# Two more 128-column warm-up matmuls ahead of cond's product, and cond's second piece on ScalarE's DMA queue

## What was changed

WARM_SHORT, the number of warm-up matmuls of 128 columns between the five of 512 columns and cond's first product, goes from 1 to 3. The DMA of cond's second piece is issued by ScalarE, between the second and the third piece of the first weight block, instead of by SyncE, where it stood third. The products, their order and all waits stay the same.

```diff
-WARM_LONG, WARM_SHORT, WARM_LAST = 5, 1, 2
+WARM_LONG, WARM_SHORT, WARM_LAST = 5, 3, 2
...
             sp.dma_start(cond_norm_sb[:, COND_FIRST[0]], cond_norm_t[:, COND_FIRST[0]]).then_inc(cond_loaded[0], 16)
             sp.dma_start(xt_sb[:, 0, 0, TOK:body_tokens], x_cols[0, :, 0, TOK:body_tokens]).then_inc(xt_first_loaded[1], 16)
-            sp.dma_start(cond_norm_sb[:, COND_FIRST[1]], cond_norm_t[:, COND_FIRST[1]]).then_inc(cond_loaded[1], 16)
             sp.dma_start(xt_sb[:, 0, 1, :], x_cols[0, :, 1, :]).then_inc(xt_loaded, 16)
...
             act.dma_start(xt_sb[:, 0, 0, 0:TOK], x_cols[0, :, 0, 0:TOK]).then_inc(xt_first_loaded[0], 16)
             for n, (k, columns) in enumerate(FIRST_PIECES):
+                if k == 1:
+                    act.dma_start(cond_norm_sb[:, COND_FIRST[1]], cond_norm_t[:, COND_FIRST[1]])\
+                        .then_inc(cond_loaded[1], 16)
                 act.dma_start(up_sb[:, 0, k, columns], up_t[:, 0, k, columns]).then_inc(up_first_loaded[n], 16)
```

## The program it belongs to

```python
scale = cond @ norm_w.T + 1.0
ms = jnp.mean(x * x, axis=-1, keepdims=True)
h = x * (scale[:, None, :] * jax.lax.rsqrt(ms + EPS))
u = h @ up_w.T
val, gate = jnp.split(u, 2, axis=-1)
h = val * jax.nn.gelu(gate, approximate=False)
hq = act_quant(h)        # per row: round(h * 127 / max|h|), scaled back
wq = weight_quant(down_w)  # to -1, 0, 1 times one mean of |down_w|
y = hq @ wq.T
return y + x
```

## Baseline

| | before |
|---|---|
| time, median of 3 runs | 216.17 us (215.06 to 216.48) |
| the profiled execution's own time | 216.51 us |
| its span | 214.7 us |
| TensorE matmuls busy | 210.9 us, 98% of the span |
| VectorE busy | 178.4 us, 83% |
| ScalarE busy | 143.4 us, 67% |
| TensorE's share of the chain that ended last | 98% |

### One profiled run, no edit

The page is one execution under the profiler, slowest core; times in us unless marked ns, Lnnn a source line. Parts: engine busy times, 40 slices in busy tenths (PEclk is TensorE's granted clock), DMA queues, the critical chain, the costliest instruction groups (busy, mean ns, idle before and its releaser), DMA issues.

```text
span 214.7 us, 4160 instructions
## 1 busy us (share of the span) xinstructions
PE 210.9 (98%) x1069; PEld 173.3 (81%) x1069; DVE 178.4 (83%) x392; ACT 143.4 (67%) x204; POOL 24.0 (11%) x122
## 2 busy tenths in 40 slices
PE   8999999999999999999999999999999999999994
PEld 4888888788788888888888888888888888888884
DVE  2489989999898948989599777979779895998884
ACT  4269798998657966369575694667753696745631
POOL 1000221001300050001400023000410005000000
PEclk9999999999999999999999999999999999999999
DMA  5992002876478532964439624695229653254565
GB/s 152 334 416 87 5 0 76 275 166 124 98 257 183 150 87 61 259 156 126 97 98 236 151 104 97 225 202 151 67 41 280 157 147 86 72 86 129 176 108 179
DMA packets 75069, 31.69 MB, mean 148 GB/s; under 512 B 64560, under 2 KB 65712, under 8 KB 74928
## 3 DMA queue, kind: packets, MB, share of 16 engines
q1 hardware_dynamic: 74480, 30.88, 53.5%
q10 hardware_dynamic: 576, 0.66, 0.9%
HBM read 19.47 MB, written 12.06 MB: 147 GB/s over the span
## 4 chain that ended last, share of the span: by engine, by line
PE 98%; DVE 0%; POOL 0%; issue 0%; POOLq 0%
PE gate_ps L486 34%; PE val_ps L486 34%; PE y_ps L513 7%; PE gate_ps L431 3%; PE y_ps L431 3%; PE val_ps L431 3%; PE spare_ps L513 2%; PE setup_ps L513 2%; PE setup_ps L486 2%; PE setup_ps L431 2%; PE y_ps L418 1%; PE spare_ps L486 1%; PE spare_ps L431 1%; PE val_ps L599 0%; PE val_ps L584 0%; PE spare_ps L423 0%
## 5 line engine op out<-in xcount | busy, mean ns | idle before, releaser
L617 ACT ACTIVATE gelu<-gate_ps,rs 128x512 f32<-128x512 f32 x58 | 38.8, 675 | 32.9 <-PE gate_ps L486 29.6
L819 DVE TENSOR_TENSOR h<-val_ps,gelu 128x512 f32<-128x512 f32 x57 | 38.7, 680 | 18.0 <-PE val_ps L486 13.1
L626 ACT ACTIVATE h_round<-h,round_bias,quant 128x1024 f32<-128x1024 f32 x28 | 34.9, 1246 | 20.3 <-DVE quant L872 20.2
L486 PE MATMUL val_ps<-up_hi,xs_hi 128*128 128x512 f32 (+1 forms) x108 | 42.7, 395 | 0.0
L486 PE MATMUL gate_ps<-up_hi,xs_hi 128*128 128x512 f32 x108 | 42.0, 389 | 0.0
L486 PE MATMUL gate_ps<-up_lo,xs_hi 128*128 128x512 f32 x108 | 42.0, 389 | 0.0
L486 PE MATMUL gate_ps<-up_hi,xs_lo 128*128 128x512 f32 x108 | 42.0, 389 | 0.0
L486 PE MATMUL val_ps<-up_hi,xs_lo 128*128 128x512 f32 (+1 forms) x108 | 41.9, 388 | 0.0
L486 PE MATMUL val_ps<-up_lo,xs_hi 128*128 128x512 f32 (+1 forms) x108 | 41.9, 388 | 0.0
L636 ACT ACTIVATE h_int<-h_round 128x1024 bf16<-128x1024 f32 x30 | 40.9, 1364 | 0.9
L886 DVE STREAM_TRANSPOSE h_blocks<-h_int 128x512 int32<-128x512 int32 x30 | 33.4, 1112 | 1.3 <-ACT h_int L636 0.9
(11 more groups left out here) (148 smaller groups left out, 253.7 us busy)
## 6 DMA issues: line engine op xcount, KB each, us to landing
block_rows<-h_blocks SPq DMA_DIRECT2D x30, 256.0 KB, 2.1
h_q<-block_rows SPq DMA_DIRECT2D x120, 64.0 KB, 2.6
x_sb<-x_rows SPq DMA_DIRECT2D x8, 512.0 KB, 3.8
xt_sb<-x_cols SPq DMA_DIRECT2D x7, 512.0 KB, 4.6
y_rows<-x_sb SPq DMA_DIRECT2D x14, 256.0 KB, 2.3
up_sb<-up_t SPq DMA_DIRECT2D x3, 512.0 KB, 9.1
down_sb<-down_t SPq DMA_DIRECT2D x1, 1024.0 KB, 11.4
y_rows<-x_sb SPq DMA_DIRECT2D x4, 128.0 KB, 1.8
```

The lines of the kernel that those rows point to most:

```text
L486: mm = nc.tensor.matmul(out[:, 0:columns.stop - columns.start], x_part, up_part[:, n, k, columns], start=(m == 0), stop=(m == len(every) - 1))
L617: nc.scalar.activation(gelu[:, gelu_slot(i, j, c), :], pair(i, j, c)[0][:, :], ACT.Gelu, scale=rs[:, j:j + 1]).then_inc(gelu_ready, 1)
L626: nc.scalar.activation(h_round[:, slot, :], h_of(i, j)[:, 0:FF], ACT.Identity, scale=quant[:, j:j + 1], bias=bias[:, :])\
L819: nc.vector.tensor_tensor(rows[:, columns], pair(i, j, c)[1][:, :], gelu[:, gelu_slot(i, j, c), :], ALU.mult)\
```

## On the chip

The kernel now needs 0.59% more time.

| | before | after |
|---|---|---|
| time, median of 22 runs each | 216.02 us (214.78 to 217.62) | 216.95 us (216.38 to 218.68) |
| ratio, 95% interval | | 1.0059 (1.0040 to 1.0079) |
| the profiled execution's own time, its span | 216.51 us, 214.7 us | 217.06 us, 215.3 us |
| matmuls busy in it | 210.9 us | 211.2 us |

The kernel is slower by 0.6%, within 1% but clear of the noise, and outside the range. The medians are only 0.4% apart, the means (217.25 and 216.00 us) 0.6%, since seven runs of the kernel after lie at 217.8 us and above.

What follows compares the result with a forecast made beforehand. The prediction took TensorE to bound the kernel, busy for 98% of the span. Its sum was 216.2 - 1.1 + 0.1 = 215.2 us, with a range of 214.4 to 216.5.

Steps and rivals of the forecast that it cites:

- what SyncE's earlier issue does: On SyncE's queue without cond's piece in front: x's columns issue 0.49 us earlier, which may give back 0.1 to 0.3 us.
- its way to the slower side: Clock rises no earlier and third weight piece, behind cond's on ScalarE's queue, lands half a microsecond late: 216.6 us.
- the wait for x's columns at 8.85 us: At the second k half: TensorE would stand for xs_hi, started by VectorE at 8.85 us; of 1.5 us, 1.0 is kept.
- The gain by the clock: In TensorE's first stretch: fuller warm-up may bring the rise from 10.1 to 6.5-8 us; about 1.5 us, some 1.0 kept.
- the 1.1 us that the prediction took off: The total gain subtracted from 216.2 us, before 0.1 us was added back.
- Cond's second piece: Before cond's second product: the piece, moved to ScalarE's queue, still has time, being needed at about 7.6 us.
- TensorE's first stretch sets the end: Whatever is won before the first body's products reach their steady rate stays won to the end.
- the warm-ups themselves were nearly free: Before cond's first product: two more short warm-ups fill 0.21 us of a hole, to about 3.64, costing 0 to 0.1 us.

## Review

### Why the prediction was wrong

The prediction was 215.2 us, a gain of 1.0, with a range of 214.4 to 216.5. The kernel took 216.95 us, 0.6% slower than before.

**The main cause.** The move of cond's second piece makes the third weight piece land late (the 256 KB of the first weight block that the second half of the inner dimension needs, the second k half). Before, ScalarE had that piece at 7.41 us; after, at 10.19. No up product of the second k half can start without it: ScalarE made `up_hi` 0.63 us long from there, TensorE started on it at 10.97 us, and the second weight block began at 13.83 us instead of 13.30. The clearest proof is the kernel in which cond's piece was there early and the third piece stayed late. It took 216.81 us, a ratio of 1.0068 (1.0038 to 1.0098), the whole loss, and TensorE stood idle 1.78 us until ScalarE, which had the piece at 10.08 us, had made its `up_hi`. In three profiled executions with the piece at 9.85, 10.08 and 10.19 us the second block began 3.63 or 3.64 us after it. That puts a floor under a kernel whose piece lands then, and the runs fit one: the fastest of 22 took 216.38 us where before's fastest took 214.78. The profiled pair alone would not have told this: TensorE was 0.46 us late already at cond's second product, the rate rose at 9.9 instead of 10.1 us and gave 0.3 us of that back, and the wait for the piece, about 0.26 us, took it again.

**Why the piece is late.** It is issued at 2.71 us instead of about 2.1, behind cond's piece, and SyncE, with one issue less, puts its 512 KB weight block out at 2.47 us instead of 3.17, now ahead of it. With cond's piece put behind it on ScalarE's queue, so that it was issued ahead of that block again, the piece was there at 7.51 us though the block left as early. With SyncE held to its old spacing but the piece itself still issued at 2.71 us, it came at 9.33 us. So both parts count: some 0.9 us for SyncE's earlier block in that pair of traces, the rest for the piece's own later place. The landing also scatters: in the three traces with both queues as before up to that piece it was usable at 7.41, 7.96 and 8.39 us, in those of the change and its near copies at 9.85 to 10.19, so the lateness is some 1.5 to 2.8 us. The Trainium skill's page "DMA: Bandwidth & Descriptors", section "Issuing engines are not separate DMA queues", says that DMAs started by ScalarE and SyncE run on the same 16 engines and interleave. The traces agree: x's columns on the one queue won 2 us from issue to landing (6.2 to 4.2) while the weight piece on the other lost 2.3 (5.2 to 7.5).

**The step that failed first: what SyncE's earlier issue does.** The prediction counted it as a gain for x's columns of 0.1 to 0.3 us. VectorE's start on them in fact hardly moved, from 8.85 to 8.76 us, as it then waited for cond's second product. The same earlier issue applied to the 512 KB block behind them, and its cost to the other queue was left out: with that order of SyncE put back, the weight piece came at 9.33 us instead of 10.19, one trace of each.

**The size of the late piece.** The prediction named the late third piece, as its way to the slower side, but gave it half a microsecond, the delay of its issue, and 216.6 us. Its landing moved by 2.78 us in the profiled pair, by about 1.5 us at the least over all traces with either order of issues. Half a microsecond would have been covered by the wait for x's columns at 8.85 us; 2.78 was not.

**The gain by the clock.** The prediction expected the fuller warm-up to bring TensorE's rise to the 2.4 GHz level forward from 10.1 us to between 6.5 and 8, and to keep 1.0 us of it. With the warm-ups alone the profiled execution did show it: starts went from 0.42 to 0.23 us apart near 7 us and the second block began at 12.30 us instead of 13.30. But the time over 12 runs was 0.9988 (0.9964 to 1.0013) of before, a gain of 0.3 us by the point estimate and not clear of zero. So the 1.0 us of the rise, most of the 1.1 us that the prediction took off, did not come either. The kernel before, with a fastest run of 214.78 us, has executions well under its profiled 216.51 us; its one trace was read as if it were all of them. That those runs are ones with an early rise is not shown, as no trace of one exists. In the kernel after, the rise near 9.9 us could bring little, as the second k half waited for its weights.

**Cond's second piece.** The prediction said that it still had time. With the move alone its product waited 0.51 us for it and started at 8.40 us; with the piece issued last, 0.78 us and 8.52 us. Both profiled executions also show a rate that rose only near 13.2 us, and took 218.8 us, with ratios of 1.0101 (1.0071 to 1.0132) and 1.0108 (1.0060 to 1.0156). So a late cond piece seems to cost too; by the traces most of it lies in the late rise. That the hole in front of the product makes the rise late is not shown: with an early table load TensorE stood 1.15 us there, after a rise near 5.3 us, and the time was 216.58 us. In the profiled execution after, its product started at 8.11 us with the 0.22 us of the issue before it and no wait for the DMA; the piece had taken 5.4 us from issue to landing, 3.9 before.

**What held.** TensorE's first stretch sets the end: in ten kernels the time less the start of the second block was 203.1 to 203.7 us, while the times went from 215.5 to 218.9. And the warm-ups themselves were nearly free: cond's first product started 0.14 us later (3.77 us, before 3.63).

**What was ruled out.** ScalarE starts 0.7 us later after the change (table load at 3.33 us, before 2.62), since it has one more DMA to issue first, and the first up product moves from 4.75 to 5.28 us. With the warm-ups and only that delay the ratio was 1.0015 (0.9979 to 1.0051); with the change and an early table load it was 1.0061 (1.0023 to 1.0098). By the point estimates it is not the main cause.

**What stays open.** The interval of ScalarE's later start reaches 1.0051, so up to 1.1 us could still come from it, though its point estimate is 0.3 us. With SyncE's issues held back by a second 32 KB load, and that load and cond's second piece then exchanging their queues, the ratio fell from 1.0064 to 1.0030 with overlapping intervals, so the share of cond's late piece at a third piece of 9.3 us is not settled. In both profiled executions TensorE did not stand for the third piece, so the 1.0064 is not explained by it as far as the traces show. Seven of the 22 runs after lie at 217.8 us and above, apart from the other 15 at 216.4 to 217.1. They carry 0.5 us of the 1.25 us by which the mean grew (216.74 us without them, 217.25 with them, before 216.00). That they are executions with a rise as late as that with the move alone would fit, but no trace of one was taken, and the floor by the third piece does not explain them.

### What to carry to other kernels

Where several DMAs are in flight, taking one off a queue lets everything behind it start earlier, and that traffic competes with the other queue: list what each queue issues in order of time over both queues, and see which piece the next stage waits for now. A small transfer put in front of an urgent one can cost it several times its own issue time; here 0.5 us of issue, together with the other queue's block going ahead, became 1.5 to 2.8 us at the landing. Price a gain against the other waits of the same stage, and a clock that rises in the middle of a stage against the spread of the runs, not against one trace.

### What the runs showed of the hardware

- DMA issues of ScalarE run beside its table load: with the load from 2.15 to 3.43 us the two next issues stood at 2.22 and 2.82 us. An issue of 64 bytes took 0.71 us of its queue, no less than one of 32 KB (0.52).
- TensorE's rise from the 1.2 to the 2.4 GHz level came before 5.3 us in two kernels and near 5.3, 7, 9.4, 9.9, 10.1 and 13.2 us in others, though all began their warm-up at 1.21 us, with the throttle's mean granted clock at 0.998 to 1.000 in all of them. The kernel with only the late start of ScalarE had a hole of 0.39 us in front of its first up product, and its rate had risen before that hole: its last warm-up weight load took 0.10 us, where the one of the kernel after took 0.15. The Trainium skill's page "TensorE: Matmul & The Clock Gate", section "Part 1: The HAM clock gate (the "warmup" mystery)", says that the point of the transition varies from run to run with the phase at the kernel's start, and gives 500 ns to either side for it. The spread here is far wider, from under 5.3 to 13.2 us, over ten kernels with holes in different places and one trace each; what sets the rise in each of them is not shown.

The table load and the issues beside it, in the timeline of the change with an early table load:

```profile
2.15 1.28 ACT L705 ACT_TABLE_LOAD   x1 [2.15 <-issue]
2.22 0.56 ACTq L706 DMA_DIRECT2D cond_norm_sb<-cond_norm_t  x1
...
2.82 0.59 ACTq L708 DMA_DIRECT2D up_sb<-up_t  x1
```
